# Softmax row sums from a column of ones, a spare PSUM bank for one small tile, and exponentials in two pieces

## What was changed

The latents get a 65th column of ones, so the weighing product also gives the row sums, scaled as the products are; ScalarE's `accum_out` goes. Eight tiles of 65 columns do not fit one bank, so tile 3 goes to bank 1, which its own entry leaves free; it is inverted and normalised by two VectorE instructions of its own, and the entry that next uses bank 1 waits for them. Every entry's exponentials and high parts are made in two pieces, each copy waiting only for its own exponentials. TensorE issues a query ahead of the weighing in the same slot, weighs a head's first entry one entry later, and only a head's second entry waits for the sum banks. GpSimd rotates the first query of batch 0 in place of VectorE, and the first phase of batch 1 begins its transposes within the last phase of batch 0.

```diff
+LONE_AT = (7, 1)
+def pieces_of(e):
+    tiles = tiles_of(e)
+    if len(tiles) == 2:
+        return tiles
+    (i, lo, hi), = tiles
+    return [(i, lo, hi // 2), (i, hi // 2, hi)]
...
+        def rotate_first():
+            chain = InOrder(pool, first_step, 4)
+            chain.start(0)
+            rows = slice(ROPE, P)
+            pool.wait_ge(half_swapped, 1)
+            pool.wait_ge(q_swapped, 1)
+            chain.step(pool.tensor_tensor(first_swap[rows, :], first_swap[rows, :], sin_d[rows, :], ALU.mult))
+            chain.step(pool.tensor_tensor(qf[rows, :], qf[rows, :], cos_d[rows, :], ALU.mult))
+            chain.step(pool.tensor_tensor(qf[rows, :], qf[rows, :], first_swap[rows, :], ALU.add))
+            chain.step(pool.tensor_tensor(qh[0][:, :], qf[:, :], one.broadcast_to([P, SEQ]), ALU.mult))
+            pool.tensor_tensor(ql[0][:, :], qf[:, :], qh[0][:, :], ALU.subtract).then_inc(q_ready, 1)
...
-            for i, lo, hi in tiles_of(e):
+            for i, lo, hi in pieces_of(e):
                 k = a * NT + i
-                ins = act.activation(scores_of(e)[:, lo:hi], scores_of(e)[:, lo:hi],
-                                     ACT.Exp, bias=nmax[:, k:k + 1], accum_out=rsum[:, a, i:i + 1])
-            ins.then_inc(exp_done, 1)
+                act.activation(scores_of(e)[:, lo:hi], scores_of(e)[:, lo:hi],
+                               ACT.Exp, bias=nmax[:, k:k + 1]).then_inc(exp_done, 1)
...
-            act.wait_ge(exp_done, s_no(b, p, e) + 1)
-            act.activation(parts[j][:, 0:cols], scores_of(e)[:, 0:cols], ACT.Copy,
-                           scale=PSCALE).then_inc(hi_ready, 1)
+            for n, (_, lo, hi) in enumerate(pieces_of(e)):
+                act.wait_ge(exp_done, p * (2 * NS) + (b * 2 * NS * PAIRS + 2 * n_scores(e) + n + 1))
+                ins = act.activation(parts[j][:, lo:hi], scores_of(e)[:, lo:hi], ACT.Copy, scale=PSCALE)
+            ins.then_inc(hi_ready, 1)
...
-            dve.reciprocal(rinv[:, a, :], rsum[:, a, :]).then_inc(rinv_ready, 1)
+            dve.reciprocal(rinv[:, a, 0:NT - 1], sums_of(a)[:, :, KL]).then_inc(rinv_ready, 1)
...
+        def invert_lone(b, p, a, last):
+            dve.wait_ge(weighed, s_no(b, p, HEAD_START[a]) + 1)
+            dve.reciprocal(rinv[:, a, NT - 1:NT], lone_of(a, last)[:, KL:KO]).then_inc(rinv_ready, 1)
+        def normalise_lone(b, p, a, last):
+            dve.wait_ge(rinv_ready, p * 4 + (2 * a + b * 2 * NH + 1))
+            dve.tensor_scalar(on[:, NT - 1, a * KL:(a + 1) * KL], lone_of(a, last)[:, 0:KL], rinv[:, a, NT - 1:NT],
+                              OSCALE, ALU.mult, ALU.mult).then_inc(lone_ready, 1)
...
         # VectorE, per slot e
+                if e == LONE_AT[1] and not first:
+                    invert_lone(b, p - 1, 1, False)
+                if e == LONE_AT[0]:
+                    invert_lone(b, p, 0, False)
                 if e:
                     low_part(b, p, e - 1)
+                if e in SUMS_AT["dve"] and not first:
+                    turn_sums(b, p - 1, SUMS_AT["dve"].index(e))
+                if e == LONE_AT[1] and not first:
+                    normalise_lone(b, p - 1, 1, False)
+                if e == LONE_AT[0]:
+                    normalise_lone(b, p, 0, False)
...
         # TensorE, the wait for a score slot
                     pe.wait_ge(lo_ready, s_no(b, of, before) + 1)
+                    if before == HEAD_START[1]:
+                        pe.wait_ge(lone_ready, head_no(b, p, 0) + 1)
+                    elif before == HEAD_START[0] and not first:
+                        pe.wait_ge(lone_ready, head_no(b, p, 0))
...
-            if e == HEAD_START[a] and not (first and b == 0):
+            if e == HEAD_START[a] + 1 and not (first and b == 0):
                 pe.wait_ge(o_ready, p * 2 + (a + b * NH - 1))
-            if e == HEAD_START[1] and not first:
+            if e == HEAD_START[1] + 1 and not first:
                 pe.wait_ge(sums_lo, p * 2 + b * 2 * PAIRS)
...
             for e in range(NE):
-                weigh_now = e in Q_SLOT
-                if weigh_now:
-                    weigh(b, p, first, e - LAG)
                 issue(b, p, e, first, last)
-                if e >= LAG and not weigh_now:
+                if e == HEAD_START[1]:
+                    weigh(b, p, first, HEAD_START[0])
+                elif e == HEAD_START[0] and not first:
+                    weigh(b, p - 1, False, HEAD_START[1])
+                if e in Q_SLOT:
+                    if last and e == Q_SLOT[1]:
+                        weigh(b, p, False, HEAD_START[1], last=True)
+                elif e >= LAG:
                     weigh(b, p, first, e - LAG)
-                elif not first and not weigh_now:
+                elif not first:
                     weigh(b, p - 1, False, e - LAG + NE)
```

More of the change, by code:

```diff
@@ L55 @@
 NS = NE - 2
+LONE, = TILES[0]
+OF_BANK = [i for i in range(NT) if i != LONE]
+ORDER = OF_BANK + [LONE]
+KO = KL + 1
 HEAD_START, HEAD_END = (0, NE // 2), (NE // 2 - 2, NE - 2)
@@ L147, in build @@
     akT_h, akT_l = (akT[:, n * 3 * SEQ:(n + 1) * 3 * SEQ].rearrange("p (a s) -> p a s", a=3) for n in range(2))
-    lat = sb("lat", [P, 2 * NT * KL], F16)
-    lat_h, lat_l = (lat[:, n * NT * KL:(n + 1) * NT * KL].rearrange("p (j c) -> p j c", j=NT) for n in range(2))
+    lat = sb("lat", [P, NT * (KO + KL)], F16)
+    lat_h, lat_l = (x.rearrange("p (j c) -> p j c", j=NT) for x in (lat[:, 0:NT * KO], lat[:, NT * KO:]))
     eps_ln, eps_rms, eps_wo, eps_z = (sb(n, [P, 1]) for n in ("eps_ln", "eps_rms", "eps_wo", "eps_z"))
@@ L158, in build @@
     nmax = sb("nmax", [P, 2 * NT])
-    rsum = sb("rsum", [P, 2, NT])
     rinv = sb("rinv", [P, 2, NT])
@@ L244, in build @@
     pgT_h, pgT_l, pz = carve(akT.bitcast(F32), PG * GC * P // 2, PG * GC * P // 2, PG * HID)
-    pxT_l = lat.bitcast(F32)
+    pxT_l = lat[:, 0:2 * PG * HID // 2].bitcast(F32)
     pxn, pg, pz = (tiles(x, PG) for x in (pxn, pg, pz))
@@ L276, in build @@
     a_queries, lat_high, lat_made = map(sem, ("a_queries", "lat_high", "lat_made"))
-    rope_step, rotate_step = sem("rope_step"), sem("rotate_step")
+    rope_step, rotate_step, first_step = sem("rope_step"), sem("rotate_step"), sem("first_step")
     q_swapped_dve = sem("q_swapped_dve")
@@ L288, in build @@
     weights_stored, wb_reloaded, we_reloaded = map(sem, ("weights_stored", "wb_reloaded", "we_reloaded"))
+    lone_ready = sem("lone_ready")
     rinv_ready, o_ready, q_copied, q_swapped, q_step, q_ready = map(sem, (
@@ L312, in head_no, with sums_of, lone_of @@
         return p * 2 + (b * NH + a)
+    def sums_of(a):
+        return ps[:, 6 + a, 0:len(OF_BANK) * KO].rearrange("p (i c) -> p i c", c=KO)
+    def lone_of(a, last):
+        bank = 2 * (Q_SLOT[1] % SLOTS) + 1 if last and a else 1
+        return ps[:, bank, 0:KO]
     def ring_of(e):
@@ L517, in split_latents @@
             pool.wait_ge(a_rows, t * GROUP + GROUP)
-            pool.tensor_tensor(lat_h[:, at, :], kk[:, :, 0:KL], one.rearrange("p (j c) -> p j c", j=1)
+            pool.memset(lat_h[:, at, KL:KO], 1.0)
+            pool.tensor_tensor(lat_h[:, at, 0:KL], kk[:, :, 0:KL], one.rearrange("p (j c) -> p j c", j=1)
                                .broadcast_to([P, GROUP, KL]), ALU.mult).then_inc(lat_high, 1)
             pool.wait_ge(lat_high, t + 1)
-            pool.tensor_tensor(lat_l[:, at, :], kk[:, :, 0:KL], lat_h[:, at, :], ALU.subtract).then_inc(lat_made, 1)
+            pool.tensor_tensor(lat_l[:, at, :], kk[:, :, 0:KL], lat_h[:, at, 0:KL], ALU.subtract).then_inc(lat_made, 1)
             pool.wait_ge(lat_made, t + 1)
@@ L556, in _ @@
                 rope_keys(b * NGROUP + g, g)
+            if b == 0:
+                rotate_first()
             rotate(b, b * NH + 1, 1)
@@ L694, in first_query @@
             act.wait_ge(q_ready, b * NH)
-            for c, n, filled, copied, swapped in ((1, b + 1, half_filled, half_copied, half_swapped),
-                                                  (0, b * NH + 1, query_filled, q_copied, q_swapped)):
+            for c, n, filled, copied, swapped in ((0, b + 1, half_filled, half_copied, half_swapped),
+                                                  (1, b * NH + 1, query_filled, q_copied, q_swapped)):
                 cols = slice(c * BANK, (c + 1) * BANK)
@@ L711, in entry @@
                 return
-            j, cols = ring_of(e), width_of(e)
+            j = ring_of(e)
             act.wait_ge(max_ready, s_no(b, p, e) + 1)
-            for i, lo, hi in tiles_of(e):
+            for i, lo, hi in pieces_of(e):
                 k = a * NT + i
-                ins = act.activation(scores_of(e)[:, lo:hi], scores_of(e)[:, lo:hi],
-                                     ACT.Exp, bias=nmax[:, k:k + 1], accum_out=rsum[:, a, i:i + 1])
-            ins.then_inc(exp_done, 1)
+                act.activation(scores_of(e)[:, lo:hi], scores_of(e)[:, lo:hi],
+                               ACT.Exp, bias=nmax[:, k:k + 1]).then_inc(exp_done, 1)
```

(89 more changed lines are left out.)

## The program it belongs to

```python
x = x + LN(attention(LN(x)))          # 32 heads, causal, 1024 x 1024 scores per head and batch
x = x + LN(ffn(LN(x)))                # base product + top-2 of 16 rank-64 experts
# attention, for each head h:
q = rms(x @ wq_a.T) @ wq_b.T          # 128 plain + 64 rotated columns
kv = x @ wkv_a.T                      # 64 latents + 64 rotated key columns, shared by all heads
scores = (q_nope @ k_nope.T + rope(q_pe) @ rope(k_pe).T) * scale      # k_nope, v = rms(kv_c) @ wkv_b.T
probs = softmax(where(causal, scores, min))
out = concat_h(probs @ v) @ wo.T
```

## The kernel as it stood

| what | before |
| --- | --- |
| time, median of three | 1461.9 us (1456.59 to 1464.1) |
| profiled execution | 1463.41 us, span 1461.5 us |
| TensorE, matmul | 1237.3 us busy, 85% |
| VectorE | 1085.7 us, 74% |
| ScalarE | 986.7 us, 68% |
| GpSimd | 777.7 us, 53% |
| the five GpSimd instructions of one query, mean | 2.354, 2.354, 2.350, 1.892 and 2.125 us |
| GpSimd in 190 to 330 us and in 860 to 1330 us | 127.49 of 140 us and 300.38 of 470 us busy |
| ScalarE in 860 to 1330 us | 379.76 of 470 us |
| VectorE in 860 to 1330 us | 374.69 of 470 us |
| TensorE in 860 to 1330 us | 396.11 of 470 us, granted clock 0.99 |

### Profiler output for the unedited kernel

The page is one execution under the profiler, slowest core; times in us unless marked ns, Lnnn a source line. Parts: engine busy times, 40 slices in busy tenths (PEclk is TensorE's granted clock), DMA queues, the critical chain, the costliest instruction groups (busy, mean ns, idle before and its releaser), DMA issues.

```text
span 1461.5 us, 35638 instructions
## 1 busy us (share of the span) xinstructions
PE 1237.3 (85%) x12848; PEld 757.1 (52%) x12848; DVE 1085.7 (74%) x1826; ACT 986.7 (68%) x1901; POOL 777.7 (53%) x408
## 2 busy tenths in 40 slices
PE   6888888878888887899986788888888888799996
PEld 4445555555555555455553455555555555544553
DVE  6657888888888887245577888888888888724555
ACT  5558888988998997111135889988998999711111
POOL 2128998987777673011111867777676767401111
PEclk9769999999999999999997999999999999999999
DMA  7849898888888888400100798888888888850000
GB/s 257 269 145 162 160 191 169 165 180 155 163 155 159 160 160 154 163 1 15 72 22 19 141 160 161 166 154 160 159 159 161 154 162 155 152 180 1 15 14 29
DMA packets 631411, 196.62 MB, mean 135 GB/s; under 512 B 612800, under 2 KB 618048, under 8 KB 630464
## 3 DMA queue, kind: packets, MB, share of 16 engines
q1 hardware_dynamic: 631360, 195.94, 63.9%
HBM read 37.36 MB, written 7.50 MB: 31 GB/s over the span
## 4 chain that ended last, share of the span: by engine, by line
issue 35%; POOL 19%; DVE 16%; ACT 12%; PE 11%; SPq 5%; DMA 1%; DVEq 1%; POOLq 0%; ACTq 0%
DVE nmax L952 6%; ACT ps L716 6%; POOL work L508 5%; POOL work L506 4%; POOL work L510 4%; ACT work L723 4%; POOL work L512 3%; SPq L382 3%; SPq L385 2%; DVE big L1000 2%; PE ps L1172 2%; DVE work L1016 2%; PE ps L1267 1%; DVE work L980 1%; POOL work L580 1%
## 5 line engine op out<-in xcount | busy, mean ns | idle before, releaser
L1016 DVE SCALAR_TENSOR_TENSOR work<-ps,work 128x1024 f16<-128x1024 f32 (+1 forms) x320 | 356.7, 1115 | 100.4 <-ACT work L723 98.1
L716 ACT ACTIVATE ps<-ps,nmax 128x512 f32<-128x512 f32 (+7 forms) x512 | 365.1, 714 | 68.8 <-DVE nmax L952 66.1
L952 DVE TENSOR_REDUCE nmax<-ps 128x1 f32<-128x512 f32 (+7 forms) x512 | 367.5, 749 | 37.2 <-PE ps L1271 36.9
L723 ACT ACTIVATE work<-ps 128x1024 f16<-128x1024 f32 (+1 forms) x320 | 300.4, 939 | 37.2 <-ACT ps L716 3.0
L1267 PE MATMUL ps<-akT,work 128*128 128x512 f16 (+3 forms) x768 | 253.1, 330 | 85.6 <-POOL work L512 54.6
L1311 PE MATMUL ps<-lat,work 128*128 128x64 f16 x2304 | 236.9, 193 | 65.3 <-DVE big L1000 50.9
L505 POOL TENSOR_TENSOR work<-work,sin_d 64x1024 f32<-64x1024 f32 x62 | 146.0, 2354 | 253.9 <-DVE work L980 175.3
L1311 PEld LDWEIGHTS ps<-lat,work 128*128 128x128 f16 x2304 | 208.9, 98 | 98.0 <-issue 79.5
L1270 PE MATMUL ps<-akT,work 128*128 128x512 f16 (+3 forms) x768 | 251.8, 328 | 0.0
L1271 PE MATMUL ps<-akT,work 128*128 128x512 f16 (+3 forms) x768 | 251.5, 328 | 0.0
L1313 PE MATMUL ps<-lat,work 128*128 128x64 f16 x2304 | 237.2, 194 | 0.0
(11 more groups left out here) (157 smaller groups left out, 2097.5 us busy)
## 6 DMA issues: line engine op xcount, KB each, us to landing
work<-work SPq DMA_TRANSPOSE x640, 3.2
work<-in_wot SPq DMA_DIRECT2D x10, 512.0 KB, 5.9
big<-in_x SPq DMA_DIRECT2D x4, 1024.0 KB, 6.7
work<-in_x SPq DMA_DIRECT2D x8, 512.0 KB, 5.0
work<-split_weights SPq DMA_DIRECT2D x2, 2048.0 KB, 13.8
out<-work SPq DMA_DIRECT2D x8, 512.0 KB, 2.8
big<-in_wot SPq DMA_DIRECT2D x6, 512.0 KB, 6.4
work<-in_wqn SPq DMA_DIRECT2D x10, 256.0 KB, 3.3
```

Of the source, the lines that this page charges most:

```text
L716: ins = act.activation(scores_of(e)[:, lo:hi], scores_of(e)[:, lo:hi], ACT.Exp, bias=nmax[:, k:k + 1], accum_out=rsum[:, a, i:i + 1])
L723: act.activation(parts[j][:, 0:cols], scores_of(e)[:, 0:cols], ACT.Copy, scale=PSCALE).then_inc(hi_ready, 1)
L952: ins = dve.tensor_reduce(nmax[:, k:k + 1], scores_of(e)[:, lo:hi], AX_X, ALU.max, negate=True)
L1016: dve.scalar_tensor_tensor(out=parts[j][:, cols:2 * cols], in0=scores_of(e)[:, 0:cols], scalar=PSCALE, in1=parts[j][:, 0:cols], op0=ALU.mu ...
```

## Expected

The prediction took a ring of GpSimd and ScalarE to bind the pair loop. Savings of 32 us, 2 to 4 us and perhaps 5 us, summed as about 38 us, less 4 us for new waits, gave 1428 us, range 1400 to 1455 us.

## Measured

Change in run time: -0.8%.

| what | before | after |
| --- | --- | --- |
| time, median of 10 executions | 1463.8 us (1451.8 to 1469.0) | 1449.1 us (1441.6 to 1451.7) |
| ratio after to before | | 0.992 (0.989 to 0.995) |
| span of the profiled execution | 1461.5 us | 1445.2 us |
| ScalarE busy | 986.7 us | 946.9 us |
| VectorE busy | 1085.7 us | 1087.9 us |

The forecast was 1428 us, 34 us less than the 1461.9 us known then; the kernel gained 15 us. Marks in the two traces cut the difference into stages. The marks are the starts of the first and of the last row maximum of each batch: 97.1, 577.7, 798.7 and 1276.2 us before, 82.4, 566.1, 781.5 and 1258.7 us after.

What follows compares the result with a forecast made beforehand.

Steps and rivals of the forecast that it cites:

- the new place of the rotation: Before the weights are folded: rotating the first query costs GpSimd 11 us, but where it was idle.
- a ring of GpSimd and ScalarE: Pair loop: a head costs 11.1 us of GpSimd plus 3.7 us of gap; with ScalarE ready, the gap shrinks to about 2.8 us.
- The term of 0.65 us a head for some 50 heads: Pair loop, heads without weight splits: ScalarE's shorter part saves 0.65 us in each, 32 us in all.
- VectorE's additions, rated at 0.4 us a head: Pair loop: the change gives VectorE about 0.4 us more work in each head.
- 4 us in all for new waits: Whole kernel: 4 us taken off the summed saving of about 38 us, for waits that the change adds.
- The wait of about 1.8 us ahead of each pair's first weighing: TensorE, each pair: this wait ahead of the weighing and the query goes, so the query is there earlier.
- The handover, forecast at 5 us: Between the two batches: the change saves perhaps 5 us there.
- The 12 heads with weight splits: Heads where GpSimd is nearly full: the change saves 2 to 4 us in them.
- its way to a slower kernel: VectorE work and lone-tile wait delay score slots over 1 us a pair; batch 0's late GpSimd start adds: 1472 us; slower 0.07.

## Review

### Why the prediction was right in direction and wrong in size

**The main cause of the gain is the start, and it was not in the sum.** That the kernel became faster, as forecast, was luck: the parts that were to bring it brought nothing. In the old kernel VectorE rotated the first query between two folds of the weights. TensorE stood idle 1.71 us for that, and in the profiled execution its granted clock then fell from 1.0 (2.4 GHz) to 0.5 (1.2 GHz) and stayed there to the end of the folds: a fold took 3.8 instead of 2.04 us, and the first row maximum came at 97.1 instead of 82.4 us. With the rotation on GpSimd there is no pause, and with that part of the change alone the kernel took 1449.5 us, where the old one took 1458.5 us on the same chip; the whole change took 1449.1 us on another. With everything that the change does to the pair loop, but the old start, it took 1458.1 us, no gain.

The clock does not fall in each execution of the old order. In that last kernel the profiled execution paused for 1.75 us, kept 1.0, had its first maximum at 83.6 us and took 1452.7 us. Its ten executions fell in two groups, at 1452.5 to 1455.5 and 1460.7 to 1466.0 us, and the old kernel's 25 in 1449.3 to 1454.9 and 1458.4 to 1466.9 us. The faster groups had mean granted clocks of 0.978 and 0.977, the slower ones of 0.970 each. So the change takes away mainly the slower of two outcomes, some 11 us apart, and is worth about 3 us against the faster one. Which stretch of an execution lost the clock is known from the profiled ones only. The start differed by 13.5 us between two of them, and the groups by 11 us: part of it is given back in the handover and the end, where the traces also differ in clock and time. The prediction called the new place of the rotation harmless for GpSimd, which was right (it ran at 54.9 to 66.3 us, in idle time), and did not ask what the old place did to TensorE: a term of its own that stood at nothing.

In the Trainium skill, "TensorE: Matmul & The Clock Gate", section "What's actually happening", the activity monitor behind that clock runs free of the kernel, so that where a stretch of work meets it differs between executions. By that rule, one and the same pause may or may not cost the clock, and the two traces agree with it: 1.71 us with a fall, 1.75 us without. That this is the reason is not shown. The section also says that activity releases the slow clock. The trace of the kernel before does not bear this out here: TensorE is counted busy in all 24 us from 70 to 94 us, and the clock stays at 0.50.

**The step that failed: that a ring of GpSimd and ScalarE bound the old loop.** The prediction read a head as 11.1 us of GpSimd plus a gap of 3.7 us, and the gap as the place where ScalarE's savings would appear. With GpSimd's work cut by 3.2 us a head (half of the columns left unrotated), the old loop kept its period: 29.79 us a pair against 29.80 us. GpSimd's gap just grew. Its idle time ended with VectorE's half of the swap, and that instruction stands in VectorE's program behind the low part of the last entry and the first maximum of the next head, as the trace of the kernel before shows:

```profile
401.58 1.23 DVE L1016 SCALAR_TENSOR_TENSOR work<-ps,work 128x1024 f16<-128x1024 f32 x1 [0.93 <-ACT work L723]
402.72 0.68 DVE L952 TENSOR_REDUCE nmax<-ps 128x1 f32<-128x512 f32 x1
403.43 0.69 DVE L980 COPY work<-work 32x1024 f32<-32x1024 f32 x1
```

ScalarE's copy of the query had ended at 402.46 us, 1.0 us before VectorE's swap began: in this order an earlier copy would not have started GpSimd earlier. The old loop was bound by the alternation of ScalarE and VectorE over the entries. That reading rests on the order of the trace and on one run: ScalarE's savings did shorten the pair, by 0.80 us, once GpSimd was short.

**The term of 0.65 us a head for some 50 heads measured 0.06 us.** The prediction made it of 1.6 us of accumulator reads and 0.5 us of waiting less and 1.3 us of extra pieces more, some 0.8 us a head. ScalarE's savings were there, and larger: in the pairs of batch 1 its busy time fell from 424.7 to 405.6 us, 0.6 us a head, and the wait between exponentials and copy, another 0.6 us, went. But its exponentials then waited 1.2 us a head longer for VectorE's maxima (47.8 us instead of 19.2 us in 360 us). With GpSimd's work cut, the loop's parts took a pair from 29.79 to 28.99 us, 0.40 us a head. With GpSimd at full length, its query chain, which is nearly as slow, took over: the second head of a pair may start only when its query is ready, TensorE waited 1.27 us for that, its second scores came late, and VectorE waited 1.00 instead of 0.30 us for them. That returned 0.69 us of the 0.80 us a pair. So GpSimd did limit the loop, but as the next limit and not the first, and through the query that TensorE waits for and not through ScalarE's late copy.

**VectorE's additions, rated at 0.4 us a head, with 4 us in all for new waits, were right in length and too cheap in effect.** The reciprocal and the scaling of the lone tile take 0.16 and 0.28 us. In the first head they cost nothing; in the second head, where VectorE also handles the transposed sums, leaving them out took 0.26 us off each pair, and the kernel took 1440.6 us, 8.5 us less. That time too would have been part of the gain.

**The wait of about 1.8 us ahead of each pair's first weighing did go**, and was worth nothing by itself: the query behind it then waited for VectorE to free its score slot, 22.4 us in 25 waits.

**The handover, forecast at 5 us, measured 5.6 us in the two traces.** It has no run of its own, and by medians the whole change is only 0.4 us faster than the first rotation alone, so how much of it reaches the time is open. The 12 heads with weight splits, forecast at 2 to 4 us, gave nothing: the pairs of batch 0 were 3.1 us longer. Where those 3 us come from was not settled; with the rotation alone or the loop's parts alone, batch 0 took 480.7 and 481.3 us.

Two sums of the prediction are off, and neither is what it missed by: its terms add up to 39 to 41 us less where it says about 38, and the price of its way to a slower kernel, 10 us, does not come out of over 1 us for each of 32 pairs.

### What to carry to other kernels

Idle time of an engine that ends with another engine's instruction says who released it, not that the two form the limit: follow that instruction back through its own engine's program order before calling a ring the bound, and ask how far away the next limit is. A saving is worth at most the distance to the next loop of nearly the same length, here 0.1 us of 0.8 us a pair. And look at the granted clock of every short serial stretch: behind a pause of under 2 us on TensorE, made by an unrelated job on the engine it waits for, the clock halved and the start took 13.5 us longer, and only in some executions, so a median over few of them can move by 10 us on that alone.

### What the hardware showed that was not expected

- The granted clock of TensorE stayed at 0.50 for some 26 us in which its matmuls followed one another and it was counted busy throughout; it was back at 1.00 only behind the folds.
- The same 1.7 us pause, at the same place, left the clock at 1.00 in another profiled execution.
- Cutting an activation into two pieces costs little: a copy of 1024 columns took 1.02 us and one of 512 took 0.60 us, so the second piece should add 0.18 us. In the timeline, where the second piece begins before the first has ended, the two took 1.08 to 1.09 us together. The accumulator read that each exponential had carried took 0.20 us.
